# Rolling the batch loop of an attention stage into a hardware loop

**Profile.** The page is one execution under the profiler, slowest core; times in us unless marked ns, Lnnn a source line. Parts: engine busy times, 40 slices in busy tenths (PEclk is TensorE's granted clock), DMA queues, the critical chain, the costliest instruction groups (busy, mean ns, idle before and its releaser), DMA issues. The chain is left out here.

```text
span 1296.4 us, 14519 instructions
## 1 busy us (share of the span) xinstructions
PE 1108.1 (85%) x4802; PEld 449.3 (35%) x4802; DVE 1020.2 (79%) x1560; ACT 668.9 (52%) x783; POOL 526.6 (41%) x403
## 2 busy tenths in 40 slices
PE   4976399999999999838999994999999998189686
PEld 2543022222222222103444442444444444034232
DVE  5678498888888888218999982888888877777888
ACT  1645048787887887925566563110000000686896
POOL 5757010534534534530011012878887884000021
PEclk9989569999999999969999997999999998599879
DMA  9799633545445544132111101121221220000011
GB/s 321 244 317 339 197 107 118 158 125 169 139 126 170 139 125 153 53 126 83 49 49 32 49 17 36 49 60 55 65 65 49 65 65 16 0 1 1 0 66 65
DMA packets 65215, 131.74 MB, mean 102 GB/s; under 512 B 13864, under 2 KB 31656, under 8 KB 61552
## 3 DMA queue, kind: packets, MB, share of 16 engines
q1 hardware_dynamic: 65152, 130.95, 31.6%
HBM read 106.53 MB, written 22.02 MB: 99 GB/s over the span
## 5 line engine op out<-in xcount | busy, mean ns | idle before, releaser
L804 DVE TENSOR_REDUCE mneg<-ps_m 128x1 f32<-128x512 f32 x512 | 319.6, 681 | 53.0 <-PE ps_m L717 52.6
L1345 PE MATMUL ps_y<-kv,toeplitz_sb 128*128 128x512 f32 x640 | 279.4, 595 | 8.9 <-POOL kv L1257 8.9
L685 ACT ACTIVATE probs<-ps_s 128x1024 f32<-128x1024 f32 x256 | 250.9, 1022 | 51.8 <-PE ps_s L739 51.7
L717 PE MATMUL ps_m<-k_stack,q_stack 112*128 112x512 bf16 x512 | 186.6, 405 | 17.1 <-DMA k_stack<-mask_k 16.0
L1345 PEld LDWEIGHTS ps_y<-kv,toeplitz_sb 128*128 128x128 f32 x640 | 121.0, 191 | 155.2 <-issue 155.2
L739 PE MATMUL ps_s<-q_stack,k_stack 112*128 112x512 bf16 x512 | 153.3, 383 | 10.7 <-ACT probs L685 10.5
L749 PE MATMUL ps_o<-probs,v_all 128*17 128x512 f32 x1024 | 134.7, 598 | 0.4 <-ACT probs L685 0.4
L1257 POOL TENSOR_TENSOR kv<-vT,ctxT_sb 128x2048 f32<-128x2048 f32 x32 | 118.8, 3712 | 39.1 <-PE ps_y L1345 32.3
L980 PE MATMUL ps_g<-w,xT_f 128*128 128x512 bf16 x512 | 120.0, 383 | 7.1 <-DVE h_f L1127 6.3
L1411 DVE TENSOR_TENSOR z<-ps_y,ctxT_sb 128x1024 f32<-128x1024 f32 x64 | 77.9, 1217 | 47.1 <-PE ps_y L1345 47.1
L1310 ACT ACTIVATE w_anchor<-w_f 128x512 f32<-128x512 f32 x32 | 20.1, 628 | 180.6 <-DMA w_f<-in_w 180.6
(11 more groups left out here) (159 smaller groups left out, 1628.3 us busy)
## 6 DMA issues: line engine op xcount, KB each, us to landing
w_sweep<-in_w SPq DMA_DIRECT2D x8, 1536.0 KB, 10.2
q_stack<-q_parts SPq DMA_DIRECT2D x96, 128.0 KB, 4.1
k_stack<-k_parts SPq DMA_DIRECT2D x96, 128.0 KB, 3.9
w_sweep<-in_w SPq DMA_DIRECT2D x16, 768.0 KB, 5.5
w_sweep<-in_w SPq DMA_DIRECT2D x16, 512.0 KB, 3.5
toeplitz_sb<-in_toeplitz SPq DMA_DIRECT2D x32, 256.0 KB, 2.7
w_f<-in_w SPq DMA_DIRECT2D x32, 256.0 KB, 2.9
k_parts<-qk_part SPq DMA_DIRECT2D x24, 256.0 KB, 7.0
```

The costliest lines, as they stand in the source:

```text
L685: nc.scalar.activation(pr[:, k % 2, 2 * slot:2 * slot + 2, :], S[:, 2 * slot:2 * slot + 2, :], ACT.Exp).then_inc(exp_done, 1)
L717: nc.tensor.matmul(M[:, bank(j), :], Q[0:ROWS, slot, hd, tc * P:(tc + 1) * P], K[0:ROWS, slot, hd, :], start=True, stop=True).then_inc(max ...
L804: nc.vector.tensor_reduce(mneg[:, h, tile % LT, tile // LT:tile // LT + 1], M[:, bank(j), :], AX.X, ALU.max, negate=True).then_inc(max_red, 1)
L1345: mm = nc.tensor.matmul(Y[:, q % 3, l2, :], T[:, g % 2, (lt - m) * P:(lt - m + 1) * P], kv[:, g % 2, m, :], start=(m == 0), stop=(m == lt))
```

**Timings so far.**

| | before |
|---|---|
| time, median of 3 | 1297.73 us (1296.76 to 1298.14) |
| time of the profiled execution | 1298.14 us |
| its span | 1296.4 us |
| TensorE (PE) busy | 1108.1 us, 85% |
| VectorE (DVE) busy | 1020.2 us, 79% |
| ScalarE (ACT) busy | 668.9 us, 52% |
| GpSimd (POOL) busy | 526.6 us, 41% |
| instruction fetches (queues q8, q14) | 63 packets, 0.79 MB |
| attention stage in the span | about 150 to 560 us |

**Task.**

```python
q = jnp.einsum('oc,bct->bot', Wq, target) + bq[None, :, None]
k = jnp.einsum('oc,bcs->bos', Wk, source) + bk[None, :, None]
v = jnp.einsum('oc,bcs->bos', Wv, source) + bv[None, :, None]
...
dot = jnp.einsum('bhdt,bhds->bhts', q, k) / math.sqrt(HEAD_DIM)
mask = target_mask[:, :, :, None] * source_mask[:, :, None, :]
dot = mask * dot - (1.0 - mask) * NEG
amap = jax.nn.softmax(dot, axis=-1) * mask
out = jnp.einsum('bhts,bhds->bhdt', amap, v)
...
x = x + jnp.tanh(g_xattn[0]) * _L0_xattn_ref(_layernorm(x, axis=-1), ctx_2048, ...)
```

**Modification.**

`over_batches` writes out batch 0 and batch 7, and puts batches 1 to 6 into a hardware loop of three iterations with two batches each, so that the buffer parity stays a constant. In the loop the batch number is a register expression, and so is every wait count and every DRAM offset made from it. The four engines that use `over_batches` get this; GpSimd's batches stay written out. The helpers for wait counts that depend on parity (`batch_loads`, `slot_loads`) are already in the form that a register expression can take.

```diff
         def over_batches(eng, batch):
 
-            for b in range(B):
-                batch(b, b % 2, b == 0, b == B - 1)
+            batch(0, 0, True, False)
+            with eng.Fori(0, (B - 2) // 2) as i:
+                batch(2 * i + 1, 1, False, False)
+                batch(2 * i + 2, 0, False, False)
+            batch(B - 1, 1, False, True)
```

**Effect.** Run time went up by 1.0%.

| | before | after |
|---|---|---|
| time, median | 1297.62 us (1296.76 to 1298.67) | 1310.69 us (1309.18 to 1313.01) |
| ratio, 95% interval | | 1.0102 [1.0089, 1.0115] |
| time and span of the profiled execution | 1298.14, 1296.4 us | 1311.82, 1310.0 us |
| instructions in the trace | 14519 | 16066 |
| TensorE, VectorE busy | 1108.1, 1020.2 us | 1114.2, 1020.2 us |

A forecast was written before the change was run, and what follows sets the result against it. TensorE was taken to set the pace in attention, busy 48.61 of 50 us. Added to 1297.7 us were 2 us for register operations and 2 us for two jumps back, giving 1301.7 us, range 1296.5 to 1311.

The forecast's parts named there:

- Slower, 1301.7 us, within 1296.5 to 1311: Whole kernel: predicted time and range; slower by over 0.2% had chance 0.53, within 0.2% 0.37, faster 0.10.
- a loss of 0.1 us in each step: Attention loop, upper case: 0.1 us lost per step would give about 1308 us; no separate chance given.
- About 0.02 us lost per step to register operations, near 2 us: Attention loop: TensorE's sequencer has little lead, seven waits per 2.8 us step; 0.02 us lost in each of 96 steps.
- the rival that the register operations are hidden: Attention loop: TensorE's sequencer stays ahead as in the gated layer's loop, everything hidden, 1298 us; within 0.2% had chance 0.37.
- 1 us for each jump back, 2 us in all: Attention loop: two jumps back to a long body whose code must be brought in again, 1 us each, unpriced by any row.
- The register operations and the branch priced from the gated layer's loop: Gated layer's loop: 50 ns per register update, 210 ns per branch, hidden there; 12.04 us a tile without branch, 12.055 with.
- SyncE's address work hidden by its slack: SyncE's extra address work is hidden, as it waits 57.7 us over 12 visits, 4.8 us a unit, for the reciprocal.

**Why the prediction was right in direction and wrong in its sum.**

The cause of the measured loss: VectorE's loop body has 298 instructions an iteration, more than its sequencer keeps, so the start of the body had to be fetched again at each of the two jumps back. At the first jump VectorE's next instruction came 4.8 us after the branch, and it stood idle for 1.9 us once more soon after. TensorE, which sets the pace and works through three banks that VectorE must empty, ran dry. With VectorE alone written out the kernel took 1297.01 us, with VectorE alone in the loop 1313.43 us, and with a body of one batch and 150 instructions, run six times, 1296.44 us; the kernel before took 1297.35 us beside them.

- *Slower, 1301.7 us, within 1296.5 to 1311.* The direction was right. The time, 1310.69 us, lies 0.3 us inside the upper edge of the range: 4 us more were forecast and 13.1 us were measured. That it lies inside is luck. The room above the sum was given for a loss of 0.1 us in each step ("about 1308"), and no such loss came; what filled it was the jumps.
- *About 0.02 us lost per step to register operations, near 2 us.* Wrong, and the rival that the register operations are hidden was right for this term. The lag between the two kernels (the start of a row-max reduction of VectorE after the change, minus its start before) went from 7.37 us after the first jump to 7.28 us before the second, over one iteration of 32 steps. With SyncE, ScalarE and TensorE in the loop and VectorE not, the ratio was 0.9998 [0.9988, 1.0008]. The guess rested on VectorE's holding TensorE back. But a sequencer that waits has time for its next register operation, so such waits hide it.
- *1 us for each jump back, 2 us in all.* This term was mis-sized: the lag rose by 7.5 us at the first jump and by 7.0 us at the second. The forecast did say that the body is several times longer than the gated layer's and may have to be brought in again. It priced this for TensorE and without a row, and did not count each engine's instructions. TensorE, with the longest body (1259 instructions an iteration in the trace), went on 0.3 us after its branch. VectorE stalled.
- *The parts of one jump*, by the lag of VectorE's reductions: first jump: 4.1 us for the first fetch, 2.0 us for the second 2.6 us later, 0.4 us won back, and 1.8 us more while TensorE's granted clock was 0.50, one of its two levels (1.2 of 2.4 GHz). Before that it had been busy 0.00, 0.82 and 0.43 us in the three stretches of 2 us from 326 to 332 us. The forecast had no term for the clock.
- *The register operations and the branch priced from the gated layer's loop, where a tile takes as long with a branch as without.* The reading was right, and it carried over to the register operations but not to the jump. That loop has 102 instructions of VectorE an iteration; this one has 298, ScalarE's 241 ran without a stall, and ScalarE's lengthened to 305 stalled 4.1 us.
- *SyncE's address work hidden by its slack.* Right: with SyncE in the loop and VectorE written out the ratio was 0.9998.

The fetch packets tell more than the count about how much is kept. Those on q14, the instruction queue of the engines other than TensorE, carry 8 KB each. Behind the first jump VectorE ran 4 instructions before it stood still again, and the further fetches (331.50, 373.61 and 416.46 us) lie 126 to 132 of its instructions apart. So the 298 begin near the end of one block of 8 KB and touch four blocks, and the next block is fetched when the one before it is entered. The body of 150 begins at the same place and touches three. ScalarE's body ran 8 instructions before its second stall when lengthened to 305, which touches four; from the same place 241 touch three. Bodies that touch three blocks jumped back without a stall, those that touch four did not. From these numbers the estimate is that four blocks are held, one of them fetched ahead. Where a body begins then counts beside its length. No run moved the start of a body, so this is not shown.

The Trainium skill, page "Runtime: NRT & Kernel Launch", section "Instruction fetch mechanics", says that a taken branch whose target is outside the two blocks held forces a fetch before execution can go on. By that rule, the trace agrees in that 4.8 us passed from VectorE's branch to its next instruction, with a fetch packet on q14 in between. The same section of the Trainium skill gives blocks of 16 KiB, 256 instructions, for all engines. Here the packets on q14 carry 8 KB and those on q8, TensorE's queue, 16 KB (0.29 MB in 36, 0.41 MB in 25), and VectorE fetched one for every 126 to 132 instructions; for the size of a block the measurement decides. The estimate of four blocks of 8 KB comes to the same amount as the two blocks of 16 KiB that the Trainium skill gives there.

Left open: why the first fetch took longer than the second. The difference lies before the packet starts: 2.7 us from the branch to the packet at 325.89 us, against 0.7 us from the last instruction to the packet at 328.94 us; from packet to next instruction it is 2.1 and 1.9 us. The loads of the next batch kept the DMA share at 0.97 from 324 to 326 us, and it was 0.58 from 328 to 330 us. Whether that contention lengthened the first fetch was not tried.

**What to carry to other kernels.**

Before rolling a loop, count the instructions of one iteration for each engine, register operations included. On VectorE and ScalarE 241 and fewer jumped back for free here, 298 and more cost 4.6 to 7.7 us per jump on a path with little slack. Between 241 and 298 nothing was measured, and the fetches suggest that the place where a body begins shifts the limit. Choose the unrolling for each engine by itself: VectorE's program did not depend on the buffer parity, so one batch per iteration halved its body and removed the loss, with more jumps than before. A loop elsewhere in the kernel that costs nothing is evidence only for bodies of its own length.

**What the runs showed of the hardware that was not expected.**

- TensorE kept its whole body of 1259 instructions. With TensorE in the loop q8, one of the two queues that carry instruction fetches, had 4 or 5 packets between 240 and 520 us, with TensorE written out 11 or 12; so q8 is TensorE's. In the changed kernel five packets of 16 KB came in the first iteration (233.79 to 313.69 us) and then none until 533.70 us. The Trainium skill, page "Runtime: NRT & Kernel Launch", section "Instruction fetch mechanics", gives TensorE a memory four times as large as that of most others. The trace agrees in that it shows TensorE keeping a body four times as long as the one that VectorE could not keep.
- A stall of instruction fetch is counted as "issue", or is put down to another engine: with ScalarE's body lengthened, its gap of 3.33 us behind the jump stands as ended by TensorE ("PE ps_o"), though ScalarE's sequencer ran nothing from 319.4 to 323.5 us. What gives it away is the loop line's branch on that sequencer and the time of the next instruction behind it.
- Register arithmetic for nearly every wait cost nothing that the trace can show: on VectorE alone it is 145 additional operations an iteration, 127 of them of 40 ns for the waits before the reductions, and the lag did not grow over the 32 steps between the jumps.
